# One written-out order for the first stage of a transformer block kernel on eight cores, value fills in three banks, and fewer dummies before layer 1

## What was changed

The order ahead of the loop is written as one string: L is a left fill, s a scan group (two scans, or one for the fifth unit), v a value fill, t the turn of the left-over maxima. The ring has four banks (5, 7, 6, 4) ahead of the loop and three (5, 7, 6) in it, counted anew from its first job. The value fills go to banks 3, 3, 1 and 4, where all four went to bank 3. The last value fill is drained inside the loop, behind the copy of the turned maxima of pair 0. The activation that loads the table of the exponential moves from behind the scans to just ahead of the stores of the queries. The loads of queries that ScalarE issues begin at scan 2, where they began at scan 0, and SyncE issues the two loads of left-over rows. Of the dummies around the turn of pair 0, the four ahead of it are gone and the four behind it stay, now in bank 0; 40 dummies follow the last fold where there were 59. Several waits of TensorE move from one place ahead of the loop to the job that needs them.

```diff
@@ -83,7 +83,7 @@
...
 SCAN_RING = 4
-TURN_LAG = 3
+PRE_ORDER = "LLvsLsLsstvssvv"
 ORDER = ("DGSSlvSDSuDAGSSDASDASGDADSSGSDSASDASSGTSDA"
...
@@ -102,10 +102,15 @@
...
             groups += [duo0, both, duo1]
-    jobs = [("left", 0, kc) for kc in range(NC)]
-    for n in range(NSCAN):
-        jobs.append(("scan", 0, n))
-        if n == TURN_LAG:
+    jobs, ahead = [], []
+    lefts, units = iter(range(NC)), iter([(0, 1), (2, 3), (4,), (5, 6), (7, 8), (9,)])
+    for token in PRE_ORDER:
+        ahead.append((token, len(jobs)))
+        if token == "L":
+            jobs.append(("left", 0, next(lefts)))
+        elif token == "s":
+            jobs += [("scan", 0, n) for n in next(units)]
+        elif token == "t":
             jobs.append(("turn_left", 0, 0))
...
@@ -453,16 +456,16 @@
...
                ("k", 3, 4, "dve"), ("v", 0, 3, "act")]
-        FIRST_BESIDE = len(pre)
-        kinds = [("v", 1, 3), ("v", 2, 3), ("v", 3, 3)]
-        pre += [(k, c, b, "act") for k, c, b in kinds]
-        beside_scan = {3 * n + 1: FIRST_BESIDE + n for n in range(len(kinds))}
+        FIRST_V = len(pre) - 1
+        pre += [("v", 1, 3, "act"), ("v", 2, 1, "act"), ("v", 3, 4, "act")]
         nth, seen = {}, {"act": 0, "dve": 0}
...
+        BANK_OF_K = [pre[nth["k", c][0]][2] for c in range(NC)]
...
@@ -492,10 +495,9 @@
...
             return slice(n, n + STRIDE * (PAIR - 1) + 1, STRIDE)
-        LEFT_AT = 6
-        BUSY = [24, 0, 59]
+        BUSY = [24, 0, 40]
         BESIDE_XT = 8
...
@@ -544,6 +546,12 @@
...
                     load_k(p, slice(0, S), part, k_loaded[p])
+                if p == 1:
+                    sp.wait_ge(ring_drained, drains(job_index("turn_left", 0)))
+                    for g in range(2):
+                        sp.dma_start(qop[64 * g:64 * g + SHIFT, :, LEFT:NQ],
+                                     left_rows[:, :].rearrange("a (b g n) -> a b g n", g=2, n=NLEFT)[:, :, g, :])\
+                          .then_inc(left_loaded, 16)
             sp.dma_start(BT[:, :], BT_in).then_inc(rec_loaded, 16)
...
@@ -784,33 +792,44 @@
...
+            act.activation(warm_col[:, :], prm[:, 0:1], ACT.Exp).then_inc(exp_warm, 1)
             for part in range(3):
...
             act.wait_ge(vst_ones, 1)
-            drain_v(0)
-            scans = [j for j, job in enumerate(JOBS) if job[0] == "scan"]
-            for n in range(NSCAN):
+            QLOAD_AT = 2
+            def copy_scan(n):
                 act.wait_ge(scan_filled, n + 1)
+                if n == 0:
+                    act.wait_ge(lo_done, NC + 1)
                 if n >= SCAN_RING:
-                    act.wait_ge(ring_drained, drains(scans[n - SCAN_RING]))
+                    act.wait_ge(ring_drained, drains(job_index("scan", 0, n - SCAN_RING)))
                 act.activation(scan_in[:, n % SCAN_RING, :], scan_bank(n), ACT.Relu).then_inc(scan_copied, 1)
-                if n in beside_scan:
-                    drain_v(pre[beside_scan[n]][1])
-                if n == 0:
+                r = n - QLOAD_AT
+                if r == 0:
                     act.wait_ge(q_stored, 3 * 16)
-                if n < NPROD:
-                    act.dma_start(qop[rows_of(SHIFT + n), 1:NP0, :], q_heads[Q_PART[n], :, 1:NP0, :]).then_inc(q_loaded, 16)
-                if n == LEFT_AT:
-                    act.wait_ge(ring_drained, drains(job_index("turn_left", 0)))
-                    for g in range(2):
-                        act.dma_start(qop[64 * g:64 * g + SHIFT, :, LEFT:NQ],
-                                      left_rows[:, :].rearrange("a (b g n) -> a b g n", g=2, n=NLEFT)[:, :, g, :])\
-                           .then_inc(left_loaded, 16)
-            act.activation(warm_col[:, :], prm[:, 0:1], ACT.Exp).then_inc(exp_warm, 1)
+                if 0 <= r < NPROD:
+                    act.dma_start(qop[rows_of(SHIFT + r), 1:NP0, :], q_heads[Q_PART[r], :, 1:NP0, :]).then_inc(q_loaded, 16)
+            made = taken = 0
+            last_v = NC - 1
+            for token, j in AHEAD:
+                if token == "v":
+                    made += 1
+                elif token == "s":
+                    first = JOBS[j][2]
+                    for n in range(first, first + (2 if SCANS[first][1] < 4 else 1)):
+                        copy_scan(n)
+                    while taken < made:
+                        drain_v(taken)
+                        taken += 1
+            while taken < last_v:
+                drain_v(taken)
+                taken += 1
...
@@ -853,6 +872,8 @@
...
                     copy_rows(n)
+                    if JOBS[n][1] == 0:
+                        drain_v(last_v)
             act.wait_ge(z_sum, 3)
...
@@ -888,6 +909,10 @@
...
                 elif kind == "v":
+                    if c == 2:
+                        pe.wait_ge(scan_copied, NSCAN - 2)
+                    elif c == 3:
+                        pe.wait_ge(ring_drained, drains(job_index("turn_left", 0)))
                     for t in range(TPC):
...
@@ -924,7 +949,7 @@
...
                 for _ in range(n):
-                    pe.matmul(ps[:, 4, :], ident_bf[:, :], partsK[:, 2, 0:CH], start=True, stop=True)
+                    pe.matmul(ps[:, 0, :], ident_bf[:, :], partsK[:, 2, 0:CH], start=True, stop=True)
...
@@ -953,7 +978,7 @@
...
-                        pe.wait_ge(dve_drained, nth["k", 2 * at][1])
+                        pe.wait_ge(dve_drained, nth["k", BANK_OF_K.index(ring_bank(j))][1])
                     if at == 0:
...
@@ -977,11 +1002,15 @@
...
                         ring_free(j + n - at)
-                        if n >= SCAN_BANKS:
-                            pe.wait_ge(scan_copied, n - SCAN_BANKS + 1)
+                        if same_bank_before(j + n - at) is None:
+                            pe.wait_ge(dve_drained, nth["k", BANK_OF_K.index(ring_bank(j + n - at))][1])
                     for n in both:
                         max_scores(ring(j + n - at), p, 2 * half, t + n - at).then_inc(ring_filled, 1)
+                    for n in both:
+                        if n >= SCAN_BANKS:
+                            pe.wait_ge(scan_copied, n - SCAN_BANKS + 1)
                     for n in both:
...
@@ -993,8 +1022,6 @@
...
                 elif kind == "turn":
-                    if p == 0:
-                        keep_warm(WARM)
                     pe.wait_ge(joined, 2 + 3 * (p + 1))
...
@@ -1038,6 +1065,9 @@
...
                 p, kt = s // SPP, KPS * (s % SPP) + i
+                if e == 0:
+                    pe.wait_ge(left_loaded, 2 * 16)
+                    pe.wait_ge(act_drained, nth["v", NC - 2][1])
                 if kt == 0:
...
@@ -1052,6 +1082,8 @@
...
                 pe.wait_ge(probs_ready, 2 * s + 2)
+                if s == 0:
+                    pe.wait_ge(act_drained, nth["v", NC - 1][1])
                 if kk == 0 and p > 0:
...
@@ -1064,25 +1096,21 @@
...
-            lefts = [j for j in range(PRE) if JOBS[j][0] == "left"]
-            beside_left = range(FIRST_BESIDE - 1, FIRST_BESIDE)
-            for n in range(beside_left.start):
+            for n in range(FIRST_V):
                 if pre[n][0] == "q":
...
                 fill_pre(n)
-            for n, j in enumerate(lefts):
-                fill_ring(j)
-                if n < len(beside_left):
-                    fill_pre(beside_left[n])
-            for j in range(len(lefts), PRE):
-                fill_ring(j)
-                if JOBS[j][0] == "scan" and JOBS[j][2] in beside_scan:
-                    fill_pre(beside_scan[JOBS[j][2]])
-            pe.wait_ge(act_drained, seen["act"])
+            filled_v = 0
+            for token, j in AHEAD:
+                if token == "v":
+                    fill_pre(FIRST_V + filled_v)
+                    filled_v += 1
+                else:
+                    fill_ring(j)
+                    if token == "s" and JOBS[j][2] % 5 < 4:
+                        fill_ring(j + 1)
...
-            pe.wait_ge(left_loaded, 2 * 16)
             for what, n in LOOP_ORDER:
...
                     scores_T(n)
```

More of the change, by code:

```diff
@@ L165, in lay_out_loop @@
     assert not groups and seen["S"] == KPS * NSTEP and seen["A"] == NSTEP and seen["o"] == NP0
[L166 to L171, removed]
+    return jobs, ahead, pre, loop
+JOBS, AHEAD, PRE, LOOP_ORDER = lay_out_loop()
 SCALAR_KINDS = ("u", "turn")
 def ring_bank(j):
-    return (5, 7, 6)[(j - FIRST_SCAN) % 3] if j >= FIRST_SCAN else (5, 7)[j % 2]
+    return (5, 7, 6, 4)[j % 4] if j < PRE else (5, 7, 6)[(j - PRE) % 3]
 def drained_by(j):
@@ L979, in fill_ring @@
                         ring_free(j + n - at)
+                        if same_bank_before(j + n - at) is None:
+                            pe.wait_ge(dve_drained, nth["k", BANK_OF_K.index(ring_bank(j + n - at))][1])
+                    for n in both:
+                        max_scores(ring(j + n - at), p, 2 * half, t + n - at).then_inc(ring_filled, 1)
+                    for n in both:
```

(2 more changed lines are left out.)

## The computation

```python
xn = layernorm(x)                                   # x: 1 x 2048 x 128
s = linear_recurrence(xn, theta, nu, gamma, B, C, D)
qkv = (xn @ W_qkv + b_qkv)                          # layer 0: 16 heads of 8
attn = softmax(q @ k.T / sqrt(8)) @ v               # all 2048 keys
moe = sum over the top 2 of 8 experts of gate * (xn @ W_e + b_e)
x = x + s * silu(attn + moe)
xn = layernorm(x)
s = sparse_attention(xn, w_qkv, w_out)              # layer 1: 16 heads of 64, window and 64 global tokens
g = silu(relu(xn @ W1 + b1) @ W2 + b2)
x = x + s * g
```

## Baseline

| | |
|---|---|
| median of 3 runs | 235.48 us |
| profiled execution, its own time | 234.77 us |
| its span, slowest core | 232.9 us |
| span of the eight cores | 231.7 to 232.9 us |
| busy share of the span | PE 89%, DVE 73%, ACT 65%, POOL 47% |

### Its profile

One profiled execution on the slowest core, in us unless ns is written; L12 is line 12 of the kernel. 1 busy time (PEld: TensorE's weight loads), 2 busy tenths in 40 slices (PEclk: granted clock), 3 DMA queues, 4 the chain that ended last, 5 costly groups with the idle time before them and its releaser, 6 DMA issues.

```text
span 232.9 us, 4884 instructions; the slowest of 8 cores (231.7 to 232.9 us)
## 1 busy us (share of the span) xinstructions
PE 207.9 (89%) x1713; PEld 105.5 (45%) x1713; DVE 169.5 (73%) x449; ACT 152.4 (65%) x299; POOL 108.7 (47%) x204
## 2 busy tenths in 40 slices
PE   6289967798999999999999999999979989999993
PEld 6154434232223223223223332545529657768882
DVE  3896654589879999899999999581187254656772
ACT  4438345775877786988998888564652478564630
POOL 5145888899999999970000291012000022343220
PEclk9758999999999999999999999999999999999998
DMA  5861365665000889820001600000000000000000
GB/s 123 189 92 25 94 142 132 108 105 93 11 3 0 183 252 253 222 96 3 0 3 46 226 3 1 4 0 3 0 0 3 0 0 0 3 0 4 1 3 23
DMA packets 11927, 14.27 MB, mean 61 GB/s; under 512 B 2573, under 2 KB 10302, under 8 KB 11390
## 3 DMA queue, kind: packets, MB, share of 16 engines
q1 hardware_dynamic: 10546, 13.05, 24.1%
q10 hardware_dynamic: 1356, 0.90, 1.4%
HBM read 8.21 MB, written 0.40 MB: 37 GB/s over the span
## 4 chain that ended last, share of the span: by engine, by line
PE 64%; DVE 22%; ACT 6%; DMA 3%; issue 3%; SPq 0%; DVEq 0%; ACTq 0%
DVE tile_max L1192 16%; PE ps L1060 12%; PE ps L1048 7%; PE ps L909 6%; PE ps L1537 4%; PE ps L506 3%; PE ps L1520 3%; DMA x_sb<-x_in 3%; PE ps L941 3%; PE ps L905 3%; PE ps L1507 3%; PE ps L961 2%; PE ps L1014 2%; PE ps L1549 2%; PE ps L883 2%
## 5 line engine op out<-in xcount | busy, mean ns | idle before, releaser
L828 ACT ACTIVATE probs<-ps 128x656 f32<-128x656 f32 x128 | 85.3, 716 | 26.5 <-PE ps L1048 25.7
L1192 DVE TENSOR_REDUCE tile_max<-ps 128x1 f32<-128x512 f32 x140 | 88.0, 685 | 7.4 <-PE ps L909 6.0
L1060 PE MATMUL ps<-probs,arena 128*9 128x328 f32 x512 | 47.5, 442 | 0.3 <-ACT probs L828 0.2
L1449 POOL TENSOR_TENSOR rot_x<-rot_x,rinv 128x408 f32<-128x408 f32 x16 | 13.5, 866 | 52.0 <-DVE rinv L1663 52.0
L1048 PE MATMUL ps<-qop,arena 64*128 64x328 bf16 x256 | 35.0, 305 | 1.5 <-ACT probs L828 1.4
L909 PE MATMUL ps<-arena,qop 64*128 64x512 bf16 x128 | 24.4, 380 | 6.3 <-DVE tile_max L1192 2.4
L1048 PEld LDWEIGHTS ps<-qop,arena 64*128 64x128 bf16 x256 | 11.0, 93 | 28.9 <-ACT probs L828 21.7
L703 POOL TENSOR_TENSOR partsK<-partsK,xqT 128x256 f32<-128x256 f32 x12 | 8.3, 728 | 29.2 <-DMA partsK<-gate_rows 29.2
L1589 ACT ACTIVATE rot_x<-rot_x,nmax 128x204 f32<-128x204 f32 x32 | 14.5, 455 | 5.1 <-DVE nmax L1655 5.1
L909 PEld LDWEIGHTS ps<-arena,qop 64*128 64x128 bf16 x128 | 7.3, 93 | 22.5 <-DVE tile_max L1192 13.8
L1655 DVE CUSTOM_DVE_ANT_0 rot_x<-ps,masks 128x204 f32<-128x204 f32 x32 | 9.9, 367 | 7.3 <-PE ps L1507 7.3
(11 more groups left out here) (212 smaller groups left out, 371.1 us busy)
## 6 DMA issues: line engine op xcount, KB each, us to landing
arena<-partsK SPq DMA_DIRECT2D x42, 64.0 KB, 2.4
wqkv_sb<-wqkv_in SPq DMA_DIRECT2D x1, 1536.0 KB, 10.4
partsK<-gate_rows SPq DMA_DIRECT2D x1, 1536.0 KB, 7.8
w_in<-rot_x SPq DMA_DIRECT2D x2, 528.0 KB, 5.7
x_sb<-keep_in SPq DMA_DIRECT2D x1, 1056.0 KB, 10.8
x_sb<-x_in SPq DMA_DIRECT2D x4, 256.0 KB, 7.3
arena<-ones SPq DMA_DIRECT2D x2, 512.0 KB, 11.6
we_sb<-we_in SPq DMA_DIRECT2D x1, 512.0 KB
```

The source lines that it names most:

```text
L828: act.activation(probs[:, e % NPROBS, :, :], exp_ps[e % 2], ACT.Exp, scale=SC0).then_inc(probs_ready, 1)
L1060: mm = pe.matmul(av_ps[32 * j:32 * j + SUM, :], vst[:, KPS * kk + i, 2 * p + g, :], probs[:, (2 * s + i) % NPROBS, g, :], start=(kk == 0), ...
L1192: dve.tensor_reduce(to, ring(j), AX.X, ALU.max).then_inc(ring_drained, 1)
L1449: pool.tensor_tensor(p, p, rinv1[:, n % NSLOT, :].unsqueeze(2).broadcast_to([P, 2, KW]), ALU.mult)\
```

## Forecast, written ahead of the run

The prediction took the loop to be bound by VectorE, TensorE and ScalarE, not by a transfer. Its sum was 235.5 - 4.5 (loop sooner) - 1.4 (fewer dummies behind the last fold) = 229.6 us, range 227.6 to 232.0 us.

## Timing with the edit

The edit saved 1.5% of the run time.

The changed kernel took 231.28 us (median of 4 runs, 230.22 to 233.13) against 235.21 us for the kernel before (4 runs, 234.88 to 235.5): ratio 0.9847, 95% interval 0.9815 to 0.9879. Run again later, it took 231.19 us, ratio 0.9843 (0.9775 to 0.9912). The profiled execution took 233.13 us; its cores span 226.6 to 231.4 us, where those of the kernel before lie within 231.7 to 232.9 us. So the gain differs from core to core, and the slowest one sets the time. A few executions of these kernels are slowed, with a lower granted clock on some cores and up to 363.69 us here, and ratios, intervals and mean spans (a mean over all cores and executions of a kernel) leave them out.

What follows compares the result with a forecast made beforehand.

Steps and rivals of the forecast that it cites:

- The stage's end: Ahead of the loop: turn of pair 0 at 38.5 to 40 us, not 43.8; first maximum 4 to 6 us sooner.
- The copies' start: Ahead of the loop: query stores behind the table load end near 28.7 us; ScalarE's copies cannot start sooner.
- What carries the stage: Ahead of the loop: four ring banks for three, new order, spread value fills, fewer dummies, earlier table load; no separate sizes.
- The loop shifts nearly whole: Loop: tied to VectorE, TensorE and ScalarE, not a transfer, it shifts nearly whole with its first maximum: 4.5 us.
- The loads that the forecast did fear: Loop: loads of keys and queries hold it where it was, part of the 237 us case; chance of slower 0.02.
- The clock: Start of layer 1: TensorE, idle after fewer dummies, falls to half its clock, in the 237 us case; slower 0.02.
- The last fold: Behind the last fold: 40 dummies end near 178.9 us, the third tile then sets the transposes' start; 1.4 us go.

## Review

### Why the prediction was right on most parts and promised too much for the whole

**What was measured.** 235.21 us became 231.28 us, 3.9 us less, where 5.9 us were forecast (229.6 us). The range, 227.6 to 232.0 us, held it, with 0.7 us to spare.

**The main cause.** The new order, with the value fills spread over banks, shortens the stage that finds the maxima of head pair 0: on core 0 the first maximum of the loop starts at 40.74 us and not at 45.04 us. With nothing changed but the dummies behind the last fold, 40 for 59, the kernel before took 233.08 us, ratio 0.9911. With three loads put back ahead of a wait, the changed kernel took 229.50 us, ratio 0.9755, and not 231.28 us, ratio 0.9847. So the change without the late loads is worth 5.8 us of 235.2 (ratio 0.9755), and one detail of it gives about 2.2 us back (0.9847 - 0.9755, times 235; by the two intervals 1.1 to 3.3 us): SyncE now waits for the left-over rows in the middle of its queue and issues their loads there, ahead of the loads of BT, CT and D_col.

**Step by step.**

- *The stage's end.* The turn of pair 0 was put at 38.5 to 40 us; it came at 37.7 to 40.3 us on the eight cores, 39.02 us on core 0. The first maximum was to come 4 to 6 us sooner. Counted from the first left fill it came 4.5 us sooner on core 0 (18.18 against 22.73 us), and 3.6 to 4.7 us sooner over the eight cores, two of them under 4. This held in the main.
- *The copies' start.* It was said that ScalarE's copies could not start before about 28.7 us, as the stores of the queries would stand behind the table load. This was wrong: the stores' issues overlap the table load (issues at 25.50 and 26.72 us, load at 26.13 us), and copies began between 25.7 and 28.4 us. It did no harm to the sum: on core 0 the copies began at 26.92 us, but ScalarE then waited about 3.6 us in all for TensorE's fills before the stage ended. That the stage still ended when it was forecast is in this part luck.
- *What carries the stage.* With the old order put back under the new banks and table load, the last join came 19.8 to 20.3 us behind the first left fill, against 20.8 to 21.0 us before and 16.0 to 17.2 us in the changed kernel. The order with the spread value fills carries about 4 us; the fourth ring bank, named first in the forecast, the table load and the rest of the change carry about 1 us together. By time, that kernel was no faster (234.08 us) than the kernel before with only its dummies reduced (233.08 us): TensorE idled 2.2 us ahead of the turn in it, and two of eight cores lost their clock there.
- *The loop shifts nearly whole.* This is the step that failed. The forecast called the loop tied to VectorE, TensorE and ScalarE rather than to a transfer, and did not set the new place of the three loads in SyncE's queue against the new time of their reader. The reader moved 4.2 us up, the loads 3.9 us down (BT issued at 40.11 and not at 36.23 us, core 0), and TensorE waited 0.95 to 1.7 us for them, on every core. The loads that the forecast did fear, those of keys and queries, held nothing: core 0 has no wait of TensorE for them between 40 and 60 us. With the three loads early the wait was gone and the whole forecast gain was there: 229.50 us against 229.6 us, and the mean span of a core was 226.1 us, 4.5 us under that of the kernel before with only its dummies reduced (230.6 us), where 4.5 us were forecast for the loop.
- *The clock.* The forecast looked for a fall at the start of layer 1, behind fewer dummies. In the profile of the changed kernel it stayed at 1.00 there on all cores. It fell instead at the start of the loop, behind the wait for D_col, to half (1.2 GHz) on four of eight cores in one execution and five of eight in another, for 3 to 7 us. In the kernel with early loads it fell on none there. Cores of the changed kernel where it fell span 228.7 us in the mean, the others 227.1 us; the time is that of the slowest core, and in these two executions that was a core where it fell. Putting four dummies back ahead of the turn, where TensorE idles 1.3 us, helped nothing (231.67 us, five cores hit). Six dummies in the wait itself, with the loads still late, gave 229.59 to 230.22 us, and the slowest core spanned 228.2 us in the mean of these executions where the changed kernel's spanned 229.6 to 229.7 us.
- *The last fold.* 1.4 us were forecast from 40 dummies in place of 59. The end of layer 1's first transposes came 1.5 us sooner behind the fold, and this change alone, made to the kernel before, measured 0.9911 (a gain of 1.4 to 2.8 us). This held.

The Trainium skill, "TensorE: Matmul & The Clock Gate", Part 1: The HAM clock gate, says that the block which watches TensorE's activity runs on its own and doesn't start anew with a kernel, and that one and the same kernel therefore measures differently from run to run; it says so of the slow matmuls at a kernel's start. The traces agree for a fall in the middle: the same kernel is hit on cores 2, 4, 5, 6 once and on cores 0, 2, 4, 6, 7 the next time. The Trainium skill, "DMA: Bandwidth & Descriptors", Anatomy of one DMA — SWDGE (gpsimd) path, states that DMA engines don't wait on semaphores and that such a wait is taken by the issuing sequencer before the transfer is dispatched. The queue agrees: SyncE stands from 33.37 to 34.81 us, and all that follows in it is later.

**What stays open.** Whether the clock stayed full between 42 and 54 us in the kernel whose wait was filled was not seen, only that its time is near that of the early loads and that none of its cores has a mean granted clock as low (0.963 to 0.971) as the worst of the changed kernel. The 2.2 us are one effect for certain (moving three loads removes all of it); how it divides into wait and clock, about 1 and 1.6 us on a core that is hit, comes from sorting the cores of three profiles. Why one core loses its clock and the next keeps it, after waits of the same length, stays open. And which part of the 4 us is the order and which the banks of the value fills, and what gives the last 1 us, wasn't tried apart.

### What to carry to other kernels

When a stage is made shorter, list every transfer whose reader moves up, and check where it stands in its queue: a load that had 6 us to spare becomes a wait when its reader comes 4 us sooner and a new wait is put in front of it. A wait placed in a queue delays all that follows, so independent loads belong ahead of it. A short idle of TensorE at a place where its work is already thin can cost more in clock (1.6 us here, on a core that is hit) than in waiting (1 us); look at the granted clock of every core, as the slowest sets the time.

### What the runs showed of the hardware that was not expected

- An idle of 1 to 2 us, in a stretch where TensorE had already been idle for 1.3 us some 3 us earlier, was enough for the clock to fall to half for 3 to 7 us, on about half of the cores, and not on those with the longest idle: in one execution a core that waited 1.70 us kept its clock, and one that waited 1.12 us lost it. With the second idle gone it fell on none of eight, with the first gone and the second kept it fell on five.
- The clock can fall elsewhere too: with early loads, core 6 of one execution lost its clock at the end of layer 0, and its 40 dummies took 5.60 us and not 4.54. TensorE of that core, and windows from 170 us:

```profile
169.29 1.48 PE L1041 MATMUL ps<-fold,outT 128*128 128x64 f32 x6 [0.66 <-ACT outT L840]
170.56 5.60 PE L508 MATMUL ps<-ident 128*128 128x128 f32 x40
176.00 0.49 PE L1491 MATMUL ps<-ident,attn_sb 128*128 128x128 f32 x3
```

```profile
170.00:172.00 2.00, 2.00 (x11) 2.00 (x11) 0.98 (x5) 0.46 (x2) 0.00 (x0) 0.50 0.00 0
...
174.00:176.00 2.00, 2.00 (x20) 2.00 (x19) 1.26 (x6) 0.20 (x1) 0.00 (x0) 1.00 0.00 0
```

  Its first transposes began 6.7 us behind the fold, the other seven cores' 5.3 us, and that core was the slowest (227.9 us).
- Between cores of one execution the first left fill begins up to 2.8 us apart (21.03 to 23.78 us in the changed kernel, 21.07 to 22.60 us before); on the latest core of the changed kernel the granted clock was 0.66 from 18 to 22 us, where the earliest had 1.00.
